# Three small-head attention stages: masked 96-row stacks with one score tile per bank, against four heads in 32-row groups with score tiles in two-bank pairs

### Which function is being tuned?

```python
# layer 0 (softmax with a guarded sum); 16 heads of 8
qkv = (layernorm(x) * gamma + beta) @ W_qkv + b_qkv
...
# layer 2
Q = rope((x @ qw).reshape(batch, seq, 16, 8), freq)      # freq[token, pair]
K = rope((x @ kw).reshape(batch, seq, 16, 8), freq)
score = einsum('bhqd,bhkd->bhqk', Q, K) / sqrt(8)
score = score - 10000000000.0 * (1.0 - causal)
score = score - max(score, axis=-1, keepdims=True)
weights = softmax(score, axis=-1)
attn = einsum('bhqk,bhkd->bhqd', weights, V)
...
# layer 3
q, k, v = split(x @ w_qkv + b_qkv)                        # (B, 16, T, 8)
q, k = rope(q), rope(k)                                    # freqs[head, pair]
attn = softmax(einsum('bhtd,bhsd->bhts', q, k) / sqrt(8)) 
out = einsum('bhts,bhsd->bhtd', attn, v) @ w_fc + b_fc
```

### Which lines change?

The projection stage is merged into the attention stage, and batch 1 is projected behind the first maxima. Units run batch by batch instead of group by group. A unit's stack now has four row groups of 32, one for a head: 24 rows of split parts, two of maxima (high and low) and six unused. Matmuls against constant 0/1 matrices expand the split parts into this layout through PSUM, two units ahead, and ScalarE copies the two stacks out; the DMAs and the masked copies are gone. Maxima and scores of a head are matmuls on 24 or 26 rows of its own row group. Scores go to two-bank pairs, two pairs deep, and one exponential instruction covers a pair (two heads). Maxima use three banks (4, 5, 6) and run three steps ahead of the scores, over the unit boundary. The maxima are placed by matmuls that add them into a copy of the query stack in a score bank. Expansion, placement and the final transposes take turns in the score banks, the result transpose in a maxima bank. The layer-2 rotation uses a second projection with column-swapped weights; the layer-3 rotation is folded into the weights. GpSimd prepares these, and resets the gate rows, beside norm stages. The constants are split into three loads, and `l2_attn` moves into the table loaded later.

```diff
         def _(sp):
-            sp.dma_start(consts[:, :], const_in).then_inc(loads["ld_const"], 16)
+            sp.dma_start(consts[:, :], const_in[:, 0:K0_N]).then_inc(loads["ld_const"], 16)
...
+        units = [(b, g) for b in range(B) for g in range(4)]
         NU = len(units)
-        MX_BANKS = [0, 1, 2]
-        ST_BANKS = [3, 4, 5]
-        NX, NS = len(MX_BANKS), len(ST_BANKS)
-        NG = QT * NJ
-        PVB, MISC = 6, 7
...
+        def stacked(u, n):
+            if n == 1:
+                return k_all[:, u, :]
+            tile, at = (sel_flat, u) if u < 4 else ((gate_parts, u - 4) if u < 6 else (x_lo, u - 6))
+            return tile[:, at * S:(at + 1) * S]
+
...
+        def s_bank(item):
+            return 2 * (s_at[item] % 2)
+
+        def m_bank(item):
+            return bank[:, MX[m_at[item] % 3], :]
+
+        def max_tile(u, i):
+
+            q, j = divmod(i, NJ)
+            return q, (j + 2) % NJ
+
+        def maxima_of(u, s):
+
+            n = u * NT_M + 2 * (s + AHEAD)
+            return [(1 + m // NT_M, m % NT_M) for m in (n, n + 1) if 1 + m // NT_M < NU]
+
         with nc.Block() as block:
-            @block.sync
...
-            def _(pool):
-                for u, (b, g) in enumerate(units):
-                    s, tok = u % 2, slice(b * S, (b + 1) * S)
-                    if b == 0:
-                        pool.wait_ge(*base_loaded[g % GROUPS_AT_ONCE].at(96 * (g // GROUPS_AT_ONCE + 1)))
-                    if u >= 2:
-                        pool.wait_ge(*st_done.at((u - 1) * NG))
-                    for j in range(1, 4):
-                        pool.tensor_scalar(KS[0:96, s, j, :], k_base(g)[0:96, tok], K("stack")[0:96, j:j + 1],
-                                           None, ALU.mult).then_inc(*built.up())
...
+                def expand(u):
+                    b, g = units[u]
+                    r = slice(32 * g, 32 * g + 32)
+                    s_free(("expand", u))
+                    for n in range(2):
+                        pe.wait_ge(*lo_done.at(2 * b + n + 1))
+                        to = bank[:, s_bank(("expand", u)) + n, :]
+                        pe.matmul(to, rows_of[n][0][r, :], his[n][r, tok(b)], start=True, stop=False)
+                        pe.matmul(to, rows_of[n][1][r, :], los[n][r, tok(b)], start=False, stop=True
+                                  ).then_inc(*ex_done.up())
+
+                def max_one(u, i):
+                    q, j = max_tile(u, i)
+                    if i == 0:
+                        pe.wait_ge(*stack_done.at(2 * u + 2))
+                    m_free(("max", u, i))
                     keys = (q + 1) * P if causal else S
-                    kr = slice(0, 96)
-                    ins = pe.matmul(bank[:, MX_BANKS[n % NX], 0:keys], query_op(u, j)[kr, q * P:(q + 1) * P],
-                                    key_op(u, j)[kr, 0:keys], start=True, stop=True)
-                    if causal:
-                        ins = pe.matmul(bank[:, MX_BANKS[n % NX], q * P:(q + 1) * P], identb[:, :], causal_s[:, :],
-                                        start=False, stop=True, skip_group_check=True)
-                    ins.then_inc(*mx_done.up())
-
-                def misc_free(pe, units_done):
-
-                    if units_done > 0:
-                        pe.wait_ge(*on_done.at(units_done))
-                    nf = sum(flush_of(v) for v in range(units_done))
-                    if nf:
-                        pe.wait_ge(*fl_used.at(nf))
-
-                def turn_maxima(u):
-                    pe.wait_ge(*mp_done.at(u + 1))
-                    misc_free(pe, u - 1)
-                    for q in range(QT):
-                        ins = pe.transpose(bank[0:8, MISC, q * P:(q + 1) * P], max_parts[:, q, :].bitcast(F32), ident)
-                    ins.then_inc(*mt_done.up())
-
-                def scores(u, n):
-                    kt, j = divmod(n, NJ)
-                    m = u * NG + n
-                    if n == 0:
-                        pe.wait_ge(*m_ready.at(u + 1))
-                    if m >= NS:
-                        pe.wait_ge(*exp_done.at(m - NS + 1))
-                    lo = kt * P if causal else 0
-                    st = bank[:, ST_BANKS[m % NS], :]
-                    ins = pe.matmul(st[:, lo:S], key_op(u, j)[:, kt * P:(kt + 1) * P], query_op(u, j)[:, lo:S],
+                    r = slice(32 * j, 32 * j + 24)
+                    to = m_bank(("max", u, i))
+                    ins = pe.matmul(to[:, 0:keys], stacked(u, 0)[r, q * P:(q + 1) * P], stacked(u, 1)[r, 0:keys],
                                     start=True, stop=True)
                     if causal:
-                        ins = pe.matmul(st[:, lo:lo + P], identb[:, :], causal_st[:, :], start=False, stop=True,
+                        ins = pe.matmul(to[:, q * P:(q + 1) * P], identb[:, :], causal_s[:, :], start=False, stop=True,
                                         skip_group_check=True)
+                    ins.then_inc(*mx_done.up())
...
+                def place_maxima(u):
+
+                    pe.wait_ge(*mp_done.at(u + 1))
+                    s_free(("rows", u))
+                    if u == 0:
+                        pe.wait_ge(*late_used.at(2))
+                    at = s_bank(("rows", u))
+                    pe.matmul(bank[:, at, :], ident_r, stacked(u, 0), start=True, stop=False, skip_group_check=True)
+                    for q in range(QT):
+                        ins = pe.matmul(bank[:, at, q * P:(q + 1) * P], max_flat[:, q, :], ident_r, start=False,
+                                        stop=True, skip_group_check=True)
+                    ins.then_inc(*mt_done.up())
+
+                def scores(u, s):
+                    kt, jj = divmod(s, 2)
+                    if s == 0:
+                        pe.wait_ge(*m_ready.at(u + 1))
+                    s_free(("scores", u, s))
+                    lo = kt * P if causal else 0
+                    for a in range(2):
+                        j = 2 * jj + a
+                        r = slice(32 * j, 32 * j + 26)
+                        to = bank[:, s_bank(("scores", u, s)) + a, :]
+                        ins = pe.matmul(to[:, lo:S], stacked(u, 1)[r, kt * P:(kt + 1) * P], QM[r, u % 2, lo:S],
+                                        start=True, stop=True)
+                    if causal:
+                        for a in range(2):
+                            to = bank[:, s_bank(("scores", u, s)) + a, :]
+                            ins = pe.matmul(to[:, lo:lo + P], identb[:, :], causal_st[:, :], start=False, stop=True,
+                                            skip_group_check=True)
                     ins.then_inc(*st_done.up())
 
                 def values(u, kt):
                     b, g = units[u]
...
+                weights_here(pe)
+                if folded:
+                    pe.matmul(bank[:, 2, 0:2], K("rot"), cols[:, C_AT["l3_bqkv"][0]:C_AT["l3_bqkv"][0] + 2],
+                              start=True, stop=True).then_inc(*bias_in.up())
+                for n in range(2):
+                    for swapped in range(2 if turned else 1):
+                        project(0, n, swapped, proj)
+                project_values(0)
+                project_values(1)
+                for u in range(2):
+                    expand(u)
+                for i in range(3):
+                    max_one(0, i)
+                pe.wait_ge(*stack_done.at(4 if turned else 2))
+                for n in range(2):
+                    for swapped in range(2 if turned else 1):
+                        project(1, n, swapped, late)
+                for i in range(3, NT_M):
+                    max_one(0, i)
+                for i in range(2 * AHEAD):
+                    if i == 2:
+                        place_maxima(0)
+                    max_one(1, i)
                 for u in range(NU):
-                    for n in range(NG):
-                        scores(u, n)
-                        if n % NJ == 1 and u * QT + n // NJ >= 1:
-                            values(*divmod(u * QT + n // NJ - 1, QT))
-                        if u + 1 < NU:
-                            for i in maxima_of(n):
-                                max_step(u + 1, i)
-                        if n == RESULT and u >= 1:
+                    for s in range(NS):
+                        scores(u, s)
+                        if s % 2 == 1 and u * QT + s // 2 >= 1:
+                            values(*divmod(u * QT + s // 2 - 1, QT))
+                        for v, i in maxima_of(u, s):
+                            max_one(v, i)
+                        if s == TURN and u >= 1:
                             turn_result(u - 1)
-                        if n == FLUSH and u >= 1 and flush_of(u - 1):
+                        if s == EXPAND and u + 2 < NU:
+                            expand(u + 2)
+                        if s == FLUSH and u >= 1 and flush_of(u - 1):
                             flush(u - 1)
```

(144 more changed lines are left out.)

351 lines of the change are left out of this document (207 added, 144 removed).

### What does the profiler show before the change?

One profiled execution on the slowest core, in us unless ns is written; L12 is line 12 of the kernel. 1 busy time (PEld: TensorE's weight loads), 2 busy tenths in 40 slices (PEclk: granted clock), 3 DMA queues, 4 the chain that ended last, 5 costly groups with the idle time before them and its releaser, 6 DMA issues. The chain is left out here.

```text
span 1928.8 us, 21033 instructions
## 1 busy us (share of the span) xinstructions
PE 1570.0 (81%) x6971; PEld 995.0 (52%) x6971; DVE 1208.0 (63%) x2558; ACT 914.1 (47%) x1633; POOL 428.1 (22%) x362
## 2 busy tenths in 40 slices
PE   3887599985999999978846997978696967699767
PEld 2443477762444444456724555866474755344433
DVE  4664699984566666636564455547676867666344
ACT  2565377771344444323322563325565756266422
POOL 2221233320000000003212322214233422422110
PEclk8899599995999999998755897758887978699769
DMA  6000101001223332200012000001010000200000
GB/s 199 17 1 1 66 34 44 34 1 34 65 66 77 80 74 66 66 4 1 1 44 66 1 1 7 1 13 64 11 44 12 33 1 1 66 1 1 1 0 11
DMA packets 28560, 63.10 MB, mean 33 GB/s; under 512 B 6667, under 2 KB 9125, under 8 KB 27941
## 3 DMA queue, kind: packets, MB, share of 16 engines
q1 hardware_dynamic: 28021, 60.59, 11.4%
q10 hardware_dynamic: 432, 1.18, 0.3%
HBM read 26.62 MB, written 0.52 MB: 14 GB/s over the span
## 5 line engine op out<-in xcount | busy, mean ns | idle before, releaser
L1124 DVE TENSOR_REDUCE neg_max<-bank 128x1 f32<-128x512 f32 (+3 forms) x384 | 216.4, 616 | 154.6 <-PE bank L1027 89.8
L1188 ACT ACTIVATE probs<-bank 128x512 f32<-128x512 f32 (+3 forms) x384 | 192.7, 544 | 128.7 <-PE bank L1058 75.9
L1701 PE MATMUL bank<-operands,KS 128*128 128x512 f32 x768 | 224.4, 402 | 12.7 <-DVE operands L1741 12.6
L1741 DVE TENSOR_TENSOR operands<-att_feat,operands 128x512 fp32r<-128x512 f32 x256 | 223.6, 874 | 0.4
L1751 DVE TENSOR_TENSOR att_feat<-att_feat,bank 128x512 f32<-128x512 f32 x256 | 175.2, 684 | 50.5 <-ACT att_feat L1725 40.5
L1684 PE MATMUL bank<-QM,KS 128*128 128x512 f32 x512 | 206.5, 407 | 0.0
L1027 PE MATMUL bank<-KS,QM 96*128 96x512 f32 (+3 forms) x384 | 166.4, 484 | 43.4 <-ACT KS L1178 36.4
L1010 POOL TENSOR_SCALAR KS<-att_feat,consts 96x512 fp32r<-96x512 f32 x72 | 111.3, 1560 | 308.9 <-PE bank L1058 152.0
L1058 PE MATMUL bank<-QM,KS 128*128 128x512 f32 (+3 forms) x384 | 152.3, 430 | 24.3 <-ACT QM L1169 22.1
L1701 PEld LDWEIGHTS bank<-operands,KS 128*128 128x128 f32 x768 | 140.4, 189 | 57.7 <-DVE operands L1741 29.0
L1713 ACT CAST operands<-att_feat 128x512 fp32r<-128x512 f32 x256 | 156.8, 613 | 9.4 <-DVE att_feat L1751 9.4
(11 more groups left out here) (298 smaller groups left out, 2744.4 us busy)
## 6 DMA issues: line engine op xcount, KB each, us to landing
probs<-in_experts SPq DMA_DIRECT2D x32, 512.0 KB, 3.5
KS<-operands SPq DMA_DIRECT2D x96, 128.0 KB, 2.4
att_feat<-operands SPq DMA_DIRECT2D x63, 128.0 KB, 3.0
sel<-operands SPq DMA_DIRECT2D x48, 128.0 KB, 2.4
QM<-operands SPq DMA_DIRECT2D x24, 128.0 KB, 2.4
gate_parts<-operands SPq DMA_DIRECT2D x24, 128.0 KB, 2.4
weights<-in_weights SPq DMA_DIRECT2D x1, 2560.0 KB, 16.5
weights<-in_weights SPq DMA_DIRECT2D x1, 1992.0 KB, 7.7
```

Source lines behind the costliest of these rows:

```text
L1124: ins = dve.tensor_reduce(o, bank[:, MX_BANKS[n % NX], 0:keys], X_AXIS, ALU.max, negate=True)
L1188: act.activation(probs[:, kt % 2, j, lo:S], bank[:, ST_BANKS[m % NS], lo:S], ACT.Exp, scale=scale).then_inc(*exp_done.up())
L1701: ins = pe.matmul(bank[:, 6 + hf, :], weight_part(n, w)[:, fs], h_part[:, m % 4, x, :].bitcast(F32R), start=False, stop=(n == first + expe ...
L1741: dve.tensor_tensor(h_part[:, i % 4, 1, :].bitcast(F32R), h_buf[:, i % 3, :], h_part[:, i % 4, 0, :], ALU.subtract).then_inc(*lo_ok.up())
```

### What were the times without the change?

| what | before |
|---|---|
| time, median of 3 runs | 1924.12 us (1918.37 to 1936.1) |
| the profiled execution's own time | 1930.56 us |
| its span | 1928.8 us |
| mean granted TensorE clock | 0.856 |
| busy: TensorE matmul, VectorE, ScalarE, GpSimd | 1570.0, 1208.0, 914.1, 428.1 us |
| maxima of the three stages (L1124), VectorE | 384 instructions, 216.4 us busy, 154.6 us idle before them |
| exponentials (L1188), ScalarE | 384 instructions, 192.7 us busy, 128.7 us idle before them |
| masked key copies (L1010), GpSimd | 72 instructions, 111.3 us busy |
| projection matmuls | layer 0 from 23.1 us, layer 2 from 1000.5 us, layer 3 until 1642.5 us (start of the last) |
| windows of 25 us with maxima in them | 25 to 175 us (layer 0), 1025 to 1150 us (layer 2), 1650 to 1800 us (layer 3) |
| VectorE's small work in a unit | split of the maxima 0.17 and 0.17 us; normalise 0.16, 0.25 and 0.29 us |
| copy of the result tile (L1195), ScalarE | mean 580 ns |

### Faster or slower?

The edit cost 4.0% of the run time.

| what | before | after |
|---|---|---|
| time, median of 4 runs | 1923.67 us (1918.37 to 1936.1) | 2020.07 us (1999.14 to 2048.73) |
| ratio, 95% interval | | 1.0398 [1.0309, 1.0487] |
| the profiled execution's own time | 1930.56 us | 2048.73 us |
| its span | 1928.8 us | 2047.0 us |
| mean granted TensorE clock | 0.856 | 0.758 |

The change made the kernel slower by 4.0%. The executions after are of two kinds: the ratio compares only the two shorter ones (1999.14 and 2005.03 us, mean clock 0.785 and 0.781) with the kernel before, and the profiled one is the longest of the four (2048.73 us, 0.758), so its stage times stand some per cent high, and by span and mean clock it spent some 120 us more at half clock than they did (an estimate). A stage is counted from the start of its first projection matmul to the end of the copy that writes its last half of results.

What follows compares the result with a forecast made beforehand. The prediction took waits, not a saturated engine, to set the pace, leaving VectorE and ScalarE about 11 us a unit. Savings of 50 (non-causal units), 25 (causal units) and 15 us (stage starts) took 1924 to 1834 us, range 1785 to 1895.

Steps and rivals of the forecast that it cites:

- The sum: 1924 us minus 90: 50 from 16 non-causal units, 25 from 8 causal units, 15 from stage starts, giving 1834 us.
- 13 us a unit: Forecast time of a non-causal attention unit, from 16.1 us before; 3 us off each of 16 units, 50 us.
- 11 us each: Per unit, VectorE: 16 maxima at 0.62 us plus about 1.1; ScalarE: wider, fewer exponentials plus four copies near 0.58 us.
- mostly waits: In the attention stages before, TensorE was said to wait for banks and stacks; matmuls 0.24 us apart, each showing 0.40.
- the strongest way to the other side: Attention stages stay at half clock, TensorE bounds a unit at some 18 us, about 1965 us in all; slower, chance 0.06.
- TensorE looks less busy: Reason given for half clock in the attention stages: clock 0.50 with TensorE busy 29.34 of 30 us in 1040:1070.
- 3 us off each causal unit: Layer 2's causal stage: shorter maxima, but masks breaking pairs; 3 us off each of its 8 units, 25 us.
- two mask matmuls per step that break the pairs: Causal stage: mask matmuls counted against its shorter maxima, within the 3 us saved per unit; no size of their own.
- the wait of 4.20 us at the unit boundary: VectorE's idle time between units until the next stack is ready; the change was to remove it by expanding two units early.
- the 5 us each forecast: Starts of the three attention stages (projection, no DMA stacking, smaller first constant load): 5 us saved each, 15 us.
- two of its terms: Unit savings, 50 us non-causal and 25 us causal, and savings at stage starts, 15 us.

### Why was the prediction wrong?

The prediction said 1834 us, in a range of 1785 to 1895, with a chance of 0.87 for faster by over 1%. The median measured was 2020.07 us, and the kernel was slower by 4.0% (ratio 1.0398 [1.0309, 1.0487]).

**The main cause: half clock.** A unit is the work of four heads of one batch; a stage has eight. The maxima and score matmuls now run on 24 or 26 rows in 32-row groups, and with them TensorE's granted clock stood at 0.50 to 0.53 (the 1.2 GHz level) in all three stages, where the kernel before had 1.00 (2.4 GHz) in their steady part. With every one of those matmuls widened to 128 rows and the order and count of instructions kept (each matmul then sums four heads, so it no longer computes the attention), the clock was 1.00 and the kernel took 1846.25 us, 0.9622 [0.9546, 0.9698] of the time before. That widened kernel is the shown size of what the row groups cost, 4% faster against 4% slower; it holds both parts, the clock and the changes of width below. The clock by itself is shown by two kernels with the same added zero matmuls at the same places: on 32 rows the clock was 0.50 and a unit of layer 0 took 23.7 us, on 128 rows it was 1.00 and the unit took 16.3 us. From the other side, the kernel before with its maxima cut from 96 to 32 rows fell to 0.50 in layer 2 and took 1.0998 [1.0874, 1.1122] times as long.

**The step that failed.** The sum took 13 us a unit. It priced VectorE and ScalarE at 11 us each and gave TensorE, which it said "mostly waits", no number of its own; that supposes the full clock and room on TensorE. Neither was there. The unit of layer 0 took 20.8 us at half clock and that of layer 2 28.4 us. Even at full clock, with the wide matmuls, the unit of layer 0 took 15.5 us: TensorE was busy 75.06 of 76 us and waited for another engine 0.8 of 65 us, while VectorE waited 17.7 us for TensorE. Before the change TensorE was already busy 72.18 of 81 us and waited 6.6 of 65 us, so "mostly waits" was a misreading.

The prediction did name half clock as the strongest way to the other side, with a unit of some 18 us and 1965 us in all, but left only 0.06 for any slower outcome and gave a wrong reason: "TensorE looks less busy". TensorE did not look less busy. In the steady part of layer 2 it was busy 190.00 of 190 us, before 65.69 of 69 us, and the clock was 0.51 against 1.00. TensorE's busy time does not tell how many rows of the array a matmul uses; the rows in the forms of the matmuls (24*128, 26*128 against 96*128, 128*128) were the sign to read. How many of the rows held data did not matter: the zeros in the masked key stack before, 72 of 96 rows for each head, did not lower the clock, and the added 128-row matmuls, whose weights are all zeros, brought it back to 1.00 in layer 0.

The Trainium skill, "TensorE: Matmul & The Clock Gate", section "What's actually happening", says that the clock follows how busy the PE has been. By that rule alone, layer 2 after would have run at full clock, since TensorE was never idle there; the trace disagrees, with 0.51, and the measurement decides. The same page, section "Packing small matmuls — row/col tiling", gives 3.07 times the speed for four 32-row matmuls of 512 columns at once. The trace agrees that they overlap (four within 0.80 us where one takes 0.79), but all of it at half clock: against wide ones behind each other at full clock, four took 0.80 us for 1.20, and two 0.79 us for 0.73.

**The causal stage: a second cost, mis-sized.** The prediction had 3 us off each causal unit, "two mask matmuls per step that break the pairs" included. The unit went from 13.9 to 28.4 us and the stage from 164.1 to 241.5 us, 77.4 of the 118.6 us that the three stages lost in the profiled execution. Without the masks the stage took 161.3 us and its unit 17.3 us, still at clock 0.50. There are four masks in a step, not two, each on 128 rows between matmuls on 24 or 26 rows. A change of width stops the overlap: at full clock, in the kernel before with 32-row maxima, matmuls of alternating width followed in 0.42 us, against 0.24 us at 96 and 128 rows. Putting the two masks of the maxima behind both maxima, with the same work, took a unit at clock 0.50 from 28.3 us to 22.7 and 22.9. The Trainium skill, "TensorEngine Tiling (Array Packing)", section "Key Properties", says "Changing tiling mode (not just tile) drains the TensorE"; the trace agrees, with 0.42 against 0.24 us.

**What held.** The stacking DMAs, the masked copies and the wait of 4.20 us at the unit boundary did go. The starts and ends of the stages were worth more than the 5 us each forecast: with wide matmuls the stages were 16.7, 24.8 and 23.8 us shorter than before, of which shorter units explain some 5 us in layer 0 (8 times 0.6) and nothing in layer 2 (14.0 against 13.9). The units were worth less than forecast even at full clock: 15.5 us and not 13. The total of 1846 us, near the forecast 1834, therefore does not confirm the sum; two of its terms erred in opposite directions, and that they nearly cancel is luck.

**What stays open.** The zero matmuls on 128 rows brought the clock back in layers 0 and 3 but not in layer 2 (0.54), although that stage has 128-row masks besides. Why is not shown. Nor was the causal stage with row groups seen at full clock, so its loss is not divided exactly between clock and changes of width. The changed kernel's shorter executions were not profiled, so where they had more of the full clock is not known; with only the order of layer 2's masks changed, layers 0 and 3 stood at 0.50 and 0.53 as well, in stages of 187.0 and 181.4 us.

### What carries over to other kernels?

Before matmuls are split into row groups, weigh the concurrency won against the clock. Four narrow matmuls at once at half clock took 0.80 us and four wide ones behind each other at full clock 1.20, but two at once took 0.79 us and two wide ones 0.73, and everything else on TensorE in that stretch, the value matmuls here (1.94 against 1.06 us), pays nearly double. If narrow matmuls are needed, put the full-array matmuls of the same stretch together, as the masks here, rather than between them (22.8 us a unit against 28.3, both at half clock), and watch the granted clock of the stage and not TensorE's busy share. A stage in which TensorE is busy throughout can be one that runs at half speed. And give every engine a number when a unit is priced: here the engine that was left without one set the pace.

### What did the runs show of the hardware?

- TensorE busy 190.00 of 190 us, on matmuls of mostly 24, 26 and 32 rows or 32 columns, was granted a clock of 0.51. The same order of work with 128 rows in the maxima and scores was granted 1.00 while busy 81.92 of 82 us.
- Adding work made a stretch faster: 16 zero matmuls on 128 rows in each unit of layer 0 took the unit from 20.8 to 16.3 us, as the clock went from 0.53 to 1.00.
- Matmuls on different 32-row groups overlap: four of 512 columns were through within 0.80 us at half clock, where one alone took 0.79.
- Alternating between 32-row and 128-row matmuls costs 0.18 us a change at full clock (0.42 against 0.24 us from start to start, 512 columns).
